# The low halves of an expert stage's activations: from two engines to GpSimd alone

## What was changed

GpSimd subtracts for all units, in their order, and VectorE for none. One semaphore counts the low halves in place of two.

```diff
-            "hid_w", "hid_hi", "hid_lo_even", "hid_lo_odd", "y", "cb", "z")}
+            "hid_w", "hid_hi", "hid_lo", "y", "cb", "z")}
...
         def need_low(eng, u):
             if u >= 0:
-                eng.wait_ge(E["hid_lo_odd" if u % 2 else "hid_lo_even"], u // 2 + 1)
+                eng.wait_ge(E["hid_lo"], u + 1)
...
-            for u in range(1, UNITS, 2):
+            for u in range(UNITS):
                 pool.wait_ge(E["hid_hi"], u + 1)
                 pool.tensor_tensor(hidh[:, u % HH, 1, :], hid[:, u % HB, :], hidh[:, u % HH, 0, :], ALU.subtract)\
-                    .then_inc(E["hid_lo_odd"], 1)
+                    .then_inc(E["hid_lo"], 1)
...
-            def hidden_low(u):
-                dve.wait_ge(E["hid_hi"], u + 1)
-                V.tensor_tensor(hidh[:, u % HH, 1, :], hid[:, u % HB, :], hidh[:, u % HH, 0, :], ALU.subtract)\
-                    .then_inc(E["hid_lo_even"], 1)
-
...
-                if u % 2 == 0:
-                    hidden_low(u)
                 if u + 2 < UNITS:
                     weigh_hidden(u + 2)
```

## The program it belongs to

```python
for _ in range(LOOPS):                       # 2
    zn = _rmsnorm(z, norm_w)
    x = zn.reshape(T, D)                     # T = 2048 tokens, D = 128
    combine = _combine_weights(x, w_macro, w_micro)       # routing, [T, 8]
    h = jax.nn.silu(jnp.einsum('td,efd->tef', x, w1))     # 8 experts, F = 256
    y = jnp.einsum('tef,edf->ted', h, w2)
    mixed = jnp.einsum('ted,te->td', y, combine)
    z = z + mixed.reshape(B, S, D)
```

## Where the time went without the edit

| | |
|---|---|
| median of 3 runs | 749.16 us (748.51 to 760.14) |
| profiled execution | 755.39 us, span 753.7 us |
| TensorE matmul busy | 646.2 us (86%) |
| VectorE busy | 452.7 us (60%) |
| ScalarE busy | 458.2 us (61%) |
| GpSimd busy | 353.5 us (47%) |
| mean granted TensorE clock | 0.944 |

### Profiler output for the unedited kernel

One profiled execution on the slowest core, in us unless ns is written; L12 is line 12 of the kernel. 1 busy time (PEld: TensorE's weight loads), 2 busy tenths in 40 slices (PEclk: granted clock), 3 DMA queues, 4 the chain that ended last, 5 costly groups with the idle time before them and its releaser, 6 DMA issues.

```text
span 753.7 us, 11202 instructions
## 1 busy us (share of the span) xinstructions
PE 646.2 (86%) x4178; PEld 256.6 (34%) x4178; DVE 452.7 (60%) x540; ACT 458.2 (61%) x803; POOL 353.5 (47%) x358
## 2 busy tenths in 40 slices
PE   5997678889999999998887779986989798789996
PEld 4542122222222222222243335532434333343442
DVE  0547565666676667550055748875687477568674
ACT  1446365757576666668544636665775876775773
POOL 4017246777777776777810077500333233223343
PEclk9879599999999999999996979996999999999999
DMA  8011307000000000000020000000000000000000
GB/s 194 1 43 43 85 1 162 9 2 1 1 2 1 2 2 2 1 2 1 1 111 1 0 1 0 1 1 0 1 0 1 1 0 1 0 1 1 14 15 28
DMA packets 11969, 13.83 MB, mean 18 GB/s; under 512 B 3488, under 2 KB 8080, under 8 KB 11536
## 3 DMA queue, kind: packets, MB, share of 16 engines
q1 hardware_dynamic: 11920, 13.18, 7.2%
HBM read 5.77 MB, written 1.05 MB: 9 GB/s over the span
## 4 chain that ended last, share of the span: by engine, by line
PE 57%; DVE 19%; ACT 11%; issue 7%; POOL 4%; DMA 1%; SPq 0%; POOLq 0%; ACTq 0%; DVEq 0%
PE bankY L681 7%; PE stT L907 7%; PE bank L665 7%; PE bank L931 7%; ACT probs L1034 5%; DVE part_max L1332 5%; PE bankM L696 4%; DVE hid L1617 3%; PE stT L632 3%; PE stT L800 3%; PE stT L636 2%; DVE hidh L1622 2%; POOL hidh L523 2%; DVE row_max L1339 1%; PE bank L821 1%
## 5 line engine op out<-in xcount | busy, mean ns | idle before, releaser
L1332 DVE TENSOR_REDUCE part_max<-stT 128x4 f32<-128x2048 f32 (+2 forms) x80 | 147.8, 1864 | 84.1 <-PE stT L636 52.8
L523 POOL TENSOR_TENSOR hidh<-hid,hidh 128x1024 f16<-128x1024 f32 x32 | 76.0, 2376 | 184.0 <-ACT hidh L1204 184.0
L1034 ACT ACTIVATE probs<-bank 128x512 f32<-128x512 f32 (+2 forms) x256 | 112.1, 491 | 58.4 <-PE bank L665 55.2
L665 PE MATMUL bank<-q_st,lat 97*128 97x512 f16 (+3 forms) x384 | 106.0, 338 | 16.5 <-ACT probs L1034 7.9
L1617 DVE TENSOR_TENSOR hid<-bankY,hid 128x1024 f32<-128x1024 f32 x64 | 78.3, 1223 | 64.4 <-PE bankY L918 56.8
L931 PE MATMUL bank<-hidh,w2h 128*128 128x512 f16 x384 | 94.3, 382 | 19.2 <-DVE hidh L1622 10.5
L907 PE MATMUL stT<-xnh,w1h 128*128 128x512 f16 x384 | 95.1, 385 | 0.0
L1204 ACT ACTIVATE hidh<-hid 128x1024 f16<-128x1024 f32 x64 | 67.1, 1049 | 16.9 <-DVE hid L1617 16.6
L479 POOL TENSOR_TENSOR probs<-probs 128x768 f32<-128x768 f32 (+1 forms) x32 | 67.1, 2098 | 21.2 <-PE bankY L681 21.2
L1199 ACT ACTIVATE hid<-stT 128x1024 f32<-128x1024 f32 x64 | 65.0, 1016 | 17.8 <-PE stT L907 17.7
L665 PEld LDWEIGHTS bank<-q_st,lat 97*128 97x128 f16 x384 | 28.3, 97 | 120.4 <-ACT probs L1034 70.3
(11 more groups left out here) (271 smaller groups left out, 950.9 us busy)
## 6 DMA issues: line engine op xcount, KB each, us to landing
q_st<-xc SPq DMA_DIRECT2D x8, 256.0 KB, 4.9
w<-in_w SPq DMA_DIRECT2D x2, 1024.0 KB, 5.9
x_rows<-in_x SPq DMA_DIRECT2D x4, 256.0 KB, 5.0
q_st<-q_hi SPq DMA_DIRECT2D x16, 64.0 KB, 2.0
q_st<-q_hi SPq DMA_DIRECT2D x8, 128.0 KB, 2.5
q_st<-sq SPq DMA_DIRECT2D x4, 256.0 KB, 5.2
out<-x_rows SPq DMA_DIRECT2D x4, 256.0 KB, 2.3
wmod<-in_wmod SPq DMA_DIRECT2D x2, 384.0 KB, 5.0
```

The lines of the kernel that those rows point to most:

```text
L523: pool.tensor_tensor(hidh[:, u % HH, 1, :], hid[:, u % HB, :], hidh[:, u % HH, 0, :], ALU.subtract)\
L665: mm(bank[e % 2][:, 0:CH - q0], lat[0:97, bq * L + kb * P:bq * L + (kb + 1) * P], q_st[0:97, GR * g + j, c * CH + q0:(c + 1) * CH], start= ...
L1034: A(probs_of(t)[:, j, 0:width], bank[e % 2][:, 0:width], ACT.Exp).then_inc(S["exp_done"], 1)
L1332: last = V.tensor_reduce(part_max[:, :, u:u + 1], heads_max[:, :, at:at + width], AX.X, ALU.max)
```

## On the chip

Run time went up by 2.6%.

The changed kernel takes 771.13 us (median of 4 runs, 769.85 to 775.10) against 752.93 us of the kernel before in the same comparison: ratio 1.0262, 95% interval 1.0207 to 1.0317. It is slower, by about 18 to 20 us. The ratio counts fast runs alone, so it is not the ratio of the two medians.

A forecast was written before the change was run, and what follows sets the result against it. The prediction took the tensor engine to set the expert stage's pace at 2.81 us per unit, with stalls besides. A net gain of 7 us, less 0.5 us at the end, led to 742.5 us, range 735 to 749.

The forecast's parts named there:

- GpSimd has room, and plain units stay at 2.81 us: Expert stage: GpSimd's 2.13 us subtraction fits a 2.81 us unit, latency leaves 1.2 us, so undisturbed units keep their pace.
- The half microsecond charged to the end: End of the expert stage: 0.5 us lost because the last two units' subtractions follow each other on GpSimd.
- The waits for VectorE's low halves vanish and part comes back as waits for GpSimd: Before the second product: 9.5 us of VectorE waits go, 7.7 us could return on GpSimd, some 2 us remain.
- Each routing stretch has nearly 5 us of VectorE time fewer, so weighing and routing end earlier; net gain 7 us: Routing stretches in three halves: about four subtractions fewer each on VectorE, work ends earlier, net gain 7 us.
- The way to the other side: Expert stage: stalls come from ScalarE, some ten late even units pay 0.9 us each, 758 us; no separate chance given.
- The range, 735 to 749 us, and a chance of 0.03 for slower by over 2%: Whole kernel: 742.5 us predicted within this range; chances 0.08 faster by over 2%, 0.89 within 2%, 0.03 slower.

## Review

### Why the prediction was wrong

The main cause: while GpSimd subtracts, VectorE's operations with two operands in SBUF are held until GpSimd's instruction ends. With twice as many subtractions on GpSimd, the operations of scaling, normalising and routing that stood in its gaps now stand beside them: the low half of the stage's normalised input went from 0.68 to 2.54 us, the product that breaks ties in the routing from 0.29 to 2.18, the scaling by the root mean square from 0.74 to 1.63 on average. Most of it falls where VectorE sets the pace: between 520 and 720 us the chain that ended last holds 12.8 us of these low halves, 6.5 us of the products and 6.2 us of the scalings. The 32 added subtractions on GpSimd, made into a buffer that nobody reads, cost 25.5 us (771.1 against 745.6 us without them). With all 64 on GpSimd and those three kinds of operation reading one operand from PSUM, the kernel took 754.9 us in place of 771.1; with the low half of the normalised input alone so, 760.3. The low half and the scaling then kept their length beside a running subtraction; the product ran clear of GpSimd, behind a neighbouring comparison that was held in its place.

- *GpSimd has room, and plain units stay at 2.81 us.* Right. After the last routing one unit still follows the other after 2.81 us, and the subtractions took 2.13 us at the median, 2.58 at the longest. The last 14 units, between the subtractions of units 49 and 63, take 40.5 us in place of 41.1. The half microsecond charged to the end, where the last two units follow each other on GpSimd, was 0.3: from the last spreading to the last second product 5.37 us in place of 5.06.
- *The waits for VectorE's low halves vanish and part comes back as waits for GpSimd.* Right: the 10.5 us of waits for VectorE's went, those for GpSimd's rose from 8.4 to 15.6, and 3.3 us remained as gain.
- *Each routing stretch has nearly 5 us of VectorE time fewer, so weighing and routing end earlier; net gain 7 us.* This is the step that failed, and with its sign. It took the lengths of VectorE's other operations as fixed. The three kinds above grew by 11.1, 5.6 and 3.6 us, 20.3 in all, in the very stretches that should have gained; TensorE waited 17.3 us more for VectorE's results (11.5 before the spreading of the routing weights, 3.6 before the router's product, 2.2 before the weights are transposed). With the even units' subtractions made by no engine, so that VectorE was relieved and GpSimd not loaded, the kernel took 745.6 us, 0.73% less than before (0.35 to 1.10%). So the relief alone was worth some 4 to 5 us, with an interval of 2.6 to 8.2 that does not exclude the 7; what the prediction put at nothing is the price of GpSimd's load on VectorE.
- *The way to the other side: late even units pay 0.9 us each for the longer subtraction, 758 us.* The direction was seen, the mechanism was not this one: that rival had the stalls come from ScalarE. With all subtractions on GpSimd but nobody waiting for those of even units, the kernel still took 771.1 us.
- *The range, 735 to 749 us, and a chance of 0.03 for slower by over 2%.* Too narrow, as they rested on durations that the change itself altered. The trace before held a hint: GpSimd's subtraction had a median of 2.13 us and a longest of 3.16, which was taken as harmless. In the order of time one of the long ones began 0.05 us after a subtraction of 1.22 us on VectorE, and was 1.03 us longer than the median.

Some of the loss is a consequence of a consequence. After a wait of 3.02 us for the scaling, TensorE's granted clock was 0.53 over the next 6.4 us, near the lower of its two levels (1.2 of 2.4 GHz); before, after a wait of 1.25 us, the low stretch was over sooner. In the windows view (the granted clock is the third number from the right) after:

```profile
670.60:677.00 6.40, 6.34 (x24) 4.33 (x25) 0.00 (x1) 2.00 (x4) 2.12 (x1) 0.53 0.01 3
```

and before:

```profile
660.00:663.00 3.00, 3.00 (x21) 2.26 (x22) 1.06 (x1) 1.53 (x2) 1.39 (x1) 0.88 0.02 5
663.00:666.40 3.40, 3.40 (x11) 1.33 (x10) 1.23 (x1) 1.60 (x2) 0.73 (x1) 0.60 0.00 0
666.40:672.00 5.60, 4.89 (x24) 2.06 (x22) 3.84 (x8) 4.45 (x6) 0.38 (x1) 1.00 0.00 1
```

Over the whole stage, before and then after (length, TensorE busy, granted clock):

```profile
531.80:747.70 215.90, 193.78 (x897) 0.99 0.02 4
```

```profile
529.50:763.60 234.10, 198.77 (x896) 0.97 0.01 4
```

TensorE was idle 13.2 us longer (35.3 in place of 22.1), near the net 14.0 us of waits (17.3 more for VectorE, 3.3 less for the low halves), and busy 5.0 us longer, which makes the 18.2 us. Of the 5.0, the first products have 2.9 and the router's product 1.4. How much of the 5.0 is the clock's was not tested.

Open: with one operand of the three kinds in PSUM the kernel is still 9.2 us above the one without the even subtractions (754.9 against 745.6). In the two traces TensorE's waits differ by as much: 5.1 us more for the low halves (15.6 against 10.5), 3.5 us more before the spreading, 0.6 us more before the weights are transposed. A left-over collision (a comparison at 1.98 us in place of 0.18, three times) may be behind the 3.5; no run separates these.

### What to carry to other kernels

Before work is moved to GpSimd, list what VectorE does beside it: each operation with two operands in SBUF can be held until GpSimd's instruction ends, so a small operation costs what the large one has left (here 0.29 us became 2.18). Count that on VectorE's path, not GpSimd's share of busy time; here 39 us taken off VectorE turned into 18 to 20 us lost. A spread between the median and the longest duration of one and the same instruction is worth a look in the order of time before it is called harmless, and an operand left in PSUM kept VectorE's operation clear of the collision here (0.68 us for the low half of the normalised input beside a running subtraction, in place of 2.54).

### What the runs showed of the hardware

- The collision shows as busy time, not as waiting: the low halves of the normalised input were busy 15.0 us in place of 3.9, with 0.0 us idle before them, and the views of waits name only those who waited for the late VectorE.
- It goes by who starts first. A VectorE subtraction of 1.22 us that began 0.05 us ahead stayed at 1.22 and GpSimd's took 3.16; with GpSimd ahead by 0.10 us a VectorE operation of 0.29 us took 2.18.
- Between two GpSimd subtractions in a row a waiting VectorE operation gets through: the pair took 4.66 us, where other pairs took 4.21 to 4.22, and the two normalising operations 5.00 us together.
- A VectorE operation with one tensor operand in SBUF was hit too: the addition of a constant on 128x8 (L1568), 0.17 us when it ran clear of GpSimd, took 0.97 before and 1.19 after (means of three). Not every such operation was: two reciprocals on one operand (L1550), which began 0.73 us after a GpSimd subtraction and ended inside it, took 0.43 us together, just as long as before the stage, where GpSimd was idle. "SBUF — State Buffer" of the Trainium skill, section "Who interferes with whom", names such scalar operations among those that can use both ports and so contend. The trace agrees in that this one was held.
